# A fused embedding and attention kernel: 64-row parts of the query and key projection on two row tiles, and a layer norm's scaling moved ahead of the key copies

## The chip, the cores and the metric

One Trainium2 chip, one core of it. The metric is the device time of one execution in microseconds (us), the median of several runs. The engines are named as the profile names them: PE (TensorE matmul), PEld (its weight loads), DVE (VectorE), ACT (ScalarE), POOL (GpSimd), SP (SyncE, which issues most transfers).

## The reference, cut to what matters

Two token streams are made first: 64 image patches per image (shifted copies, layer norm over 3840 numbers, projection to 192) and 128 text tokens per sequence (embedding rows, layer norm, a trace update). Then one block runs on the 192 tokens of each of the 16 images:

```
h = h + attn(layernorm(h))           # 12 heads of 16, feature map of 32, then a projection
h = h + ffn(layernorm(h))            # int8 activations and weights, 192 -> 192

# attn, per head, on the normalised tokens x
q, k, v = x @ qkv_w.T                # 192 -> 3 * 192
kf = exp(k @ R - |k|^2 / 2)          # qf likewise from q
out = (qf @ (kf.T @ v)) / (qf @ sum(kf))
# ffn
x8 = clip(round(layernorm(h) / 0.02), -128, 127)
h + (x8 @ weight_t) * 0.0002 + bias
```

All of the attention is float32; only the ffn's matmuls take bf16 operands.

## The kernel before, in words

**Setup** (the first 105 us or so): loads, transposed weights, the patch and text embeddings. The transposed query and key weights are `wqkT_a` (the first 128 of the 192 input features on 128 partitions) and `wqkT_b` (the other 64, and a 65th row of zeros), each with three groups of 128 columns. A group is four heads: 64 columns of queries and 64 of keys. Both are filled by the ACT copies of a list called `EARLY` (L418).

**Steps.** The 16 images are taken as 8 pairs of 384 tokens. `steps` (L265) runs step s = 0 to 7; steps 2 to 6 are a loop on the engines. In step s three pairs are in work at once, and `on` says which parts exist:

- `on[0]`, pair s: transpose of the normalised rows into bank 6 (128 features) and bank 7 (64 features), ACT copies of them to `xT_a` and `xT_b` (65 rows, the last of ones), then the query and key projection, the values.
- `on[1]`, pair s-1: exponentials of keys and queries (banks 2 and 3 in turn), the product of keys and values, the attention.
- `on[2]`, pair s-2: output projection, second layer norm, quantised rows, ffn, rows out.

A tail after step 7 finishes the last two pairs.

**What sets the order.** Each engine runs its own instruction list, in the order of the code, and waits at semaphores written out by hand. On PE a step is: key logits, transposes of the attention rows, more logits, output projection, transposes of the new rows (`turn_rows(xn, ...)`), two query logits, the query and key projection, `weigh_values`, values, transposes of the quantised rows, `attend_texts`, `attend_patches`, ffn.

**The projection** goes group by group into banks 4, 5, 4 (L1364 to L1372). For group 2 PE waits until group 0 has been read out of bank 4 by DVE (`k_copied`) and ACT (`q_split`):

```python
for g in range(G):
    if g == 2:
        pe.wait_ge(k_copied, 3 * s + 1)
        pe.wait_ge(q_split, 3 * s + 1)
    sl = slice(g * 128, (g + 1) * 128)
    accumulate(bank[4 + g % 2][:, 0:PT],
               [(wqkT_a[:, sl], xT_a), (wqkT_b[:, sl], xT_b)]).then_inc(qk_mm, 1)
```

`accumulate` (its matmul is L1193) adds the product of 128 features and that of 65 rows in one bank. The profile counts two MATMULs for each of these float32 products. For each group ACT writes the squares of the queries (L513) and the queries (L514), and later the squares of the keys (L517, signals `k_squared`); DVE copies the keys (L952).

**DVE in a step**: add of the output projection (L936), statistics of the second layer norm (L940, L944), statistics of the next pair (L913, L916), the three key copies (L952), then `quantise`: the scaling of the second layer norm (L960, waits for POOL's reciprocal root `ln2_rstd`, L641), two rounding passes and the cast (L964 to L968, signals `q8_ready`), then `mask_products` (L894, L896, signals `kvm_ready`, which `attend_texts` waits for), then the normalised rows of the next pair (L925). POOL in a step: L639 and L641 for the second layer norm, L632 and L634 for the next pair's, then a bias add over 128x576 (L645).

Of the kernel before, what the change touches and what calls it, by code (L numbers as in the profile page):

```python
# [5 lines left out]
ALU = mybir.AluOpType  # L6
# [42 lines left out]
def early_fusion_embed(nc, x, x_txt, ln_weight, ln_bias, proj_weight, proj_bias, wte, W_proj, ln_w, ln_b,  # L49
                       W_val, W_out, trace0, qkv_w, att_proj_w, att_proj_b, rand_matrix, ffn_w, ffn_b, out):  # L50
    with ExitStack() as ctx:
# [3 lines left out]
        def sem(name):  # L55
            return ctx.enter_context(nc.semaphore(name))

        bank = [ctx.enter_context(nc.psum_tensor(f"bank{i}", [128, 512], F32)) for i in range(8)]

# [10 lines left out]
        wo_a, wo_b = sb("wo_a", [DA, D]), sb("wo_b", [DB, D])  # L70
        wqkT_a, wqkT_b = sb("wqkT_a", [DA, G * 128]), sb("wqkT_b", [DB + 1, G * 128])
        wvoT_a, wvoT_b = sb("wvoT_a", [DA, 2 * D]), sb("wvoT_b", [DB + 1, 2 * D])
# [74 lines left out]
        xn = cut(128, 3 * D).rearrange("p (t d) -> p t d", t=3)  # L147
        xT_a, xT_b = cut(DA, PT), cut(DB + 1, PT)
        Sq = cut(128, G * PT).rearrange("p (g n) -> p g n", g=G)
# [54 lines left out]
        xT_mm, b6_evac, b7_evac = sem("xT_mm"), sem("b6_evac"), sem("b7_evac")  # L204
        qk_mm, k_copied, k_squared, q_split = sem("qk_mm"), sem("k_copied"), sem("k_squared"), sem("q_split")
        lg_mm, exp_done = sem("lg_mm"), sem("exp_done")
# [104 lines left out]
        def norm_rows(eng, q):  # L311

            eng.wait_ge(norm3_ready, q + 1)
            eng.dma_start(nrow[q:6:3, :], norm3[:, q, :, :].rearrange("p v k -> p (v k)")).then_inc(ld["nrow"], 16)

        def tile_rows(t):
            return bank[t // 2][:, (t % 2) * D:(t % 2 + 1) * D]
# [86 lines left out]
        def _(act):  # L404
# [7 lines left out]
            for n, (what, src, dst) in enumerate(EARLY):  # L412
                act.wait_ge(wt_mm, n + 1)
                parts, cols = dst.shape
                if what == "tr0":
                    nc.scalar.mul(dst, bank[n % 2][0:parts, 0:cols], DECAY).then_inc(wt_evac, 1)
                else:
                    nc.scalar.copy(dst, bank[n % 2][0:parts, 0:cols]).then_inc(wt_evac, 1)  # L418

# [57 lines left out]
            def step(s, on):  # L477
# [21 lines left out]
                if on[0]:  # L499
                    act.wait_ge(xT_mm, 2 * s + 1)  # L500
                    nc.scalar.copy(xT_a, bank[6][:, 0:PT]).then_inc(b6_evac, 1)
                    act.wait_ge(xT_mm, 2 * s + 2)
                    nc.scalar.copy(xT_b[0:DB, :], bank[7][0:DB, 0:PT]).then_inc(b7_evac, 1)
                if on == (True, False, False):
# [160 lines left out]
        def _(dve):  # L665
# [24 lines left out]
            nc.vector.memset(ones[:, :], 1.0).then_inc(ones_ready, 1)  # L690
            nc.vector.memset(wqkT_b[DB:DB + 1, :], 0.0)
            nc.vector.memset(wvoT_b[DB:DB + 1, 0:D], 0.0)
# [192 lines left out]
            for i in range(2):  # L885
                nc.vector.memset(vp[i * NP:(i + 1) * NP, :, i, GD:GD + 1], 1.0)
            nc.vector.memset(xT_b[DB:DB + 1, :], 1.0)
            nc.vector.memset(oT_b[DB:DB + 1, :], 1.0).then_inc(const_ready, 1)
# [40 lines left out]
            def step(s, on):  # L929
# [27 lines left out]
                def quantise():  # L957
                    dve.wait_ge(ln2_rstd, s - 1)
                    for t in range(3):
                        ins = nc.vector.tensor_scalar(xn2[:, t * D:(t + 1) * D], Hp[:, t, :], mv2[:, t, 0:1],  # L960
                                                      rs2[:, t:t + 1], ALU.subtract, ALU.mult)
                    ins.then_inc(xn2_ready, 1)
                    dve.wait_ge(xn2_ready, s - 1)
# [128 lines left out]
        def _(pe):  # L1092
# [227 lines left out]
            def step(s, on):  # L1320
# [42 lines left out]
                if on[0]:  # L1363
                    pe.wait_ge(b6_evac, freed6(s, on, "v"))  # L1364
                    pe.wait_ge(b7_evac, freed(s, on, "v"))
                    for g in range(G):
                        if g == 2:
                            pe.wait_ge(k_copied, 3 * s + 1)
                            pe.wait_ge(q_split, 3 * s + 1)
                        sl = slice(g * 128, (g + 1) * 128)  # L1370
                        accumulate(bank[4 + g % 2][:, 0:PT],
                                   [(wqkT_a[:, sl], xT_a), (wqkT_b[:, sl], xT_b)]).then_inc(qk_mm, 1)  # L1372
                if on[1]:
# [4 lines left out]
                if on[0]:  # L1378
                    if first:
                        pe.wait_ge(tx_evac, PAIRS)  # L1380
                    else:
                        pe.wait_ge(rows_freed, freed(s, on, "v") - 1)
                    for t in range(3):
                        ins = accumulate(bank[t // 2][:, (t % 2) * D:(t % 2 + 1) * D],
                                         [(rows_of(xT_a, t), wvoT_a[:, 0:D]), (rows_of(xT_b, t), wvoT_b[:, 0:D])])
                    ins.then_inc(v_mm, 1)
# [7 lines left out]
                if on[1]:  # L1394
# [5 lines left out]
                    attend_texts()  # L1400
                    if on[0]:
                        pe.wait_ge(k_copied, 3 * s + 3)
                        pe.wait_ge(q_split, 3 * s + 3)
                    attend_patches()
# [91 lines left out]
```

## Time and profile before

| | before |
|---|---|
| device time, median of 3 runs | 282.36 us (281.91 to 286.06) |
| the profiled execution: device time, span | 279.43 us, 277.7 us |
| PE busy in the span | 239.4 us (86%) |
| DVE, ACT, POOL busy | 177.2, 124.5, 72.1 us |

A row of a timeline gives the start (us from the span's start), how long the merged run of equal instructions lasts, engine, line, operation, what is written and read, shapes and count; in brackets the idle time of the engine before it and who ended it. A matmul's recorded time holds its latency, so the pace of PE is read from start to start. The 277.7 us are the span of one profiled execution; sums are made against that execution.

### The profile page before, as it was taken

The numbers are of one execution on the slowest core, as the hardware profiler recorded it, in microseconds if no ns is written. First come the engines' busy times: TensorE is split into PE (matmuls) and PEld (weight loads), VectorE is DVE, ScalarE is ACT, GpSimd is POOL, SyncE is SP. The second block draws the span as 40 slices with busy tenths as digits, with TensorE's granted clock in tenths as the row PEclk, the third lists the DMA queues.
The fourth block names the chain that finished last, engine by engine and source line by source line (L and its number), as shares of the span: only waits on it lengthen the run. The fifth ranks groups of instructions, "written<-read, shape, count | busy, mean of one in ns | idle before, by whom it ended". The sixth has DMA issues, their size and how long they took to land.

```text
span 277.7 us, 4553 instructions
## 1 busy us (share of the span) xinstructions
PE 239.4 (86%) x1454; PEld 196.5 (71%) x1454; DVE 177.2 (64%) x523; ACT 124.5 (45%) x290; POOL 72.1 (26%) x110
## 2 busy tenths in 40 slices
PE   2557999709999999899999999999999999999631
PEld 1114787209899899586878969869789699698521
DVE  5995998739888964243548467477474664663682
ACT  1103635203644442487356655574566555743210
POOL 7778950000262040010113041050040310301240
PEclk9999999966999999999999999999999999999985
DMA  5999999940000001300000010100100101001012
GB/s 145 290 254 229 154 120 134 137 65 2 1 1 2 0 0 46 70 0 2 0 1 2 3 41 0 41 1 0 42 0 3 40 1 40 4 0 42 0 41 48
DMA packets 18136, 13.93 MB, mean 50 GB/s; under 512 B 3623, under 2 KB 17000, under 8 KB 18120
## 3 DMA queue, kind: packets, MB, share of 16 engines
q1 hardware_dynamic: 16422, 11.53, 22.9%
q0 software_dynamic: 864, 1.77, 2.9%
q10 hardware_dynamic: 834, 0.42, 0.6%
q8 instruction: 8, 0.13, 0.2%
q14 instruction: 8, 0.07, 0.1%
HBM read 10.53 MB, written 2.36 MB: 46 GB/s over the span
## 4 chain that ended last, share of the span: by engine, by line
PE 60%; SPq 17%; DVE 10%; issue 5%; DMA 4%; ACT 1%; POOL 0%; POOLq 0%; DVEq 0%
PE bank L1193 41%; SPq L365 11%; PE bank L1095 8%; PE bank L1187 5%; SPq L325 4%; PE bank L1292 3%; DMA xp<-in_x_dram 3%; PE bank L1289 2%; DVE junk L772 1%; DMA norm<-in_L_tok_ln_weight_dram 1%; DVE arena L901 1%; DVE arena L774 1%; SPq L332 1%; ACT arena L517 0%; DVE junk L841 0%
## 5 line engine op out<-in xcount | busy, mean ns | idle before, releaser
L1095 PE MATMUL bank<-ident,arena 128*128 128x128 f32 (+1 forms) x160 | 22.9, 284 | 12.7 <-DVE arena L774 9.4
L1095 PEld LDWEIGHTS bank<-ident,arena 128*128 128x128 f32 (+1 forms) x160 | 18.2, 136 | 16.5 <-issue 12.4
L952 DVE COPY arena<-bank 64x384 f32<-64x384 f32 x24 | 13.5, 561 | 18.8 <-PE bank L1193 18.3
L1193 PE MATMUL bank<-wvoT_a,arena 128*128 128x192 f32 x96 | 23.9, 330 | 0.0
L1193 PE MATMUL bank<-wvoT_b,arena 65*128 65x192 f32 x96 | 23.5, 325 | 0.0
L639 POOL TENSOR_SCALAR arena<-arena 128x3 f32<-128x3 f32 x6 | 1.4, 235 | 84.1 <-DVE arena L944 84.1
L1187 PE MATMUL bank<-wfT,arena 128*128 128x192 f32 x128 | 22.0, 327 | 0.0
L1187 PEld LDWEIGHTS bank<-wfT,arena 128*128 128x128 f32 x128 | 20.6, 190 | 0.0
L1193 PE MATMUL bank<-arena,wqkT_a 128*128 128x384 f32 x48 | 20.2, 501 | 0.1
L1193 PE MATMUL bank<-arena,wqkT_b 65*128 65x384 f32 x48 | 19.4, 485 | 0.0
L1193 PE MATMUL bank<-bdk,arena 128*128 128x128 f32 x144 | 19.1, 278 | 0.1
L592 POOL DMA_INDIRECT rows<-in_L_txt_wte_dram,idx x18 | 17.5, 971 | 5.4 <-issue 5.4
L1193 PE MATMUL bank<-arena 128*128 128x68 f32 (+1 forms) x144 | 18.0, 280 | 0.7 <-DVE arena L896 0.7
L1193 PEld LDWEIGHTS bank<-wvoT_a,arena 128*128 128x128 f32 x96 | 16.7, 190 | 2.1
L1193 PE MATMUL bank<-arena,bdq 128*128 128x384 f32 x48 | 18.1, 487 | 0.0
L1193 PEld LDWEIGHTS bank<-bdk,arena 128*128 128x128 f32 x144 | 17.3, 192 | 0.6 <-ACT arena L517 0.4
L936 DVE TENSOR_TENSOR rows<-bank,rows 128x384 f32 (+1 forms) x6 | 3.3, 558 | 22.2 <-PE bank L1193 22.2
L1193 PEld LDWEIGHTS bank<-arena 128*128 128x128 f32 x144 | 16.9, 192 | 0.9 <-DVE arena L896 0.9
L1193 PEld LDWEIGHTS bank<-wvoT_b,arena 65*128 65x128 f32 x96 | 16.9, 190 | 0.0
L513 ACT ACTIVATE arena<-bank 64x384 f32<-64x384 f32 x24 | 11.6, 482 | 10.1 <-PE bank L1193 10.0
L481 ACT ACTIVATE arena<-bank 128x384 f32<-128x384 f32 x21 | 10.3, 491 | 12.6 <-PE bank L1193 11.9
L1104 PE MATMUL bank<-arena,sel 6*128 6x480 bf16 x24 | 9.3, 498 | 6.4 <-DVE arena L713 4.2
(247 smaller groups left out, 540.2 us busy)
## 6 DMA issues: line engine op xcount, KB each, us to landing
arena<-n_L_tok_proj_weight_dram SPq DMA_DIRECT2D x6, 480.0 KB, 6.1
xp<-in_x_dram SPq DMA_DIRECT2D x18, 144.0 KB, 9.8
out_dram<-rows SPq DMA_DIRECT2D x7, 192.0 KB
out_dram<-rows SPq DMA_DIRECT2D x9, 96.0 KB
xp<-in_x_dram SPq DMA_DIRECT2D x6, 136.0 KB, 10.0
rows<-arena SPq DMA_DIRECT2D x16, 48.0 KB
wval<-in_L_txt_W_val_dram SPq DMA_DIRECT2D x1, 384.0 KB, 6.0
wp<-in_L_txt_W_proj_dram SPq DMA_DIRECT2D x1, 384.0 KB, 11.1
```

The lines of the kernel that those rows point to most:

```text
L325: sp.dma_start(dst, src).then_inc(ld[name], 16)
L365: sp.dma_start(xp4[h * B:(h + 1) * B, c, r0:r0 + y1 - y0, 1:1 + IMG], x[:, c, y0:y1, :]).then_inc(ldx[h], 16)
L481: nc.scalar.activation(kf[:, t, :], bank[2 + t % 2][:, 0:G * GM], ACT.Exp).then_inc(exp_done, 1)
L513: nc.scalar.activation(Sq[GD:128, g, :], z[0:GD, 0:PT], ACT.Square)
L592: pool.indirect_dma_start(tok[:, t, :], None, wte, bass.IndirectOffsetOnAxis(idx[:, t:t + 1], 0)).then_inc(ldtok[t], 16)
L952: nc.vector.tensor_copy(Sk[GD:128, g, :], z[GD:128, 0:PT]).then_inc(k_copied, 1)
L1095: return nc.tensor.transpose(dst, src, idt[lo:lo + n, lo:lo + n])
L1104: ins = nc.tensor.matmul(bank[rows_bank(n) + k][:, 0:KB], sel[:, which, :], nrow4[:, k, 16 * c:16 * c + 16, :], start=True, stop=True)
L1187: ins = nc.tensor.matmul(bank[4 + w % 2][:, 0:D], xcT[:, w % 2, j, :], wfT[:, j, :], start=(j == 0), stop=(j == PCH - 1))
L1193: ins = nc.tensor.matmul(dst, a, b, start=(n == 0), stop=(n == len(pairs) - 1))
L1289: nc.tensor.matmul(bank[6][:, c:c + 2 * (GD + 1)], kf[:, 0, f], vp[:, g].rearrange("p i n -> p (i n)"), start=True, stop=False)
L1292: ins = nc.tensor.matmul(bank[6][:, c + i * (GD + 1):c + (i + 1) * (GD + 1)], kf[:, 1 + i, f], vt[:, i, g, :], start=False, stop=(i == 1))
```

## The change

- The 64 features on `wqkT_b` and `xT_b` are written twice, on partitions 0 to 63 and 64 to 127: one more ACT copy in setup (behind L418) and one more in each step (ahead of L503). The 65th row of `wqkT_b` and its memset go; the row of ones of `xT_b` goes too (the values still read 65 rows of it, against a weight row of zeros).
- The projection issues all 128-row products first, then all 64-row products. Groups 0 and 1 go to banks 4 and 5, group 2 in two halves of 192 tokens to banks 2 and 3 (one tensor `banks23` now). In the 64-row part group 0 uses partitions 0 to 63 and group 1 partitions 64 to 127 (two row tiles), and so do the two halves of group 2.
- The wait for bank 4 goes. Before group 2 PE waits for `exp_done` 6s (banks 2 and 3 read by the previous pair's exponentials). `qk_mm` becomes three semaphores. `attend_patches` no longer waits for group 2's readers.
- On DVE the scaling of the second layer norm (L960) is moved ahead of the key copies.

```diff
-        wqkT_a, wqkT_b = sb("wqkT_a", [DA, G * 128]), sb("wqkT_b", [DB + 1, G * 128])
+        wqkT_a, wqkT_b = sb("wqkT_a", [DA, G * 128]), sb("wqkT_b", [2 * DB, G * 128])
...
+                    if n == 1:
+                        nc.scalar.copy(wqkT_b[DB:2 * DB, :], bank[n % 2][0:DB, 0:cols])
                     nc.scalar.copy(dst, bank[n % 2][0:parts, 0:cols]).then_inc(wt_evac, 1)
...
                     act.wait_ge(xT_mm, 2 * s + 2)
+                    nc.scalar.copy(xT_b[DB:2 * DB, :], bank[7][0:DB, 0:PT])
                     nc.scalar.copy(xT_b[0:DB, :], bank[7][0:DB, 0:PT]).then_inc(b7_evac, 1)
...
-                            act.wait_ge(qk_mm, 3 * s + g + 1)
-                            z = bank[4 + g % 2]
-                            nc.scalar.activation(Sq[GD:128, g, :], z[0:GD, 0:PT], ACT.Square)
-                            nc.scalar.copy(Sq[0:GD, g, :], z[0:GD, 0:PT]).then_inc(q_split, 1)
+                            act.wait_ge(qk_mm[g], (1 + g // 2) * (s + 1))
+                            z = qk_sums(g, 0, GD)
+                            nc.scalar.activation(halves(Sq[GD:128, g, :]), z, ACT.Square)
+                            nc.scalar.copy(halves(Sq[0:GD, g, :]), z).then_inc(q_split, 1)
...
                 if on[2] and more(s):
                     pair_stats(s + 1)
+                if on[2]:
+                    dve.wait_ge(ln2_rstd, s - 1)
+                    for t in range(3):
+                        ins = nc.vector.tensor_scalar(xn2[:, t * D:(t + 1) * D], Hp[:, t, :], mv2[:, t, 0:1],
+                                                      rs2[:, t:t + 1], ALU.subtract, ALU.mult)
+                    ins.then_inc(xn2_ready, 1)
                 if on[0]:
                     for g in range(G):
-                        dve.wait_ge(qk_mm, 3 * s + g + 1)
-                        z = bank[4 + g % 2]
-                        nc.vector.tensor_copy(Sk[GD:128, g, :], z[GD:128, 0:PT]).then_inc(k_copied, 1)
+                        dve.wait_ge(qk_mm[g], (1 + g // 2) * (s + 1))
+                        nc.vector.tensor_copy(halves(Sk[GD:128, g, :]), qk_sums(g, GD, 128)).then_inc(k_copied, 1)
...
                     pe.wait_ge(b6_evac, freed6(s, on, "v"))
+                    for g in range(2):
+                        nc.tensor.matmul(bank[4 + g][:, 0:PT], wqkT_a[:, g * 128:(g + 1) * 128], xT_a,
+                                         start=True, stop=False)
+                    if on[1]:
+                        pe.wait_ge(exp_done, 6 * s)
+                    for i in range(2):
+                        nc.tensor.matmul(bank[2 + i][:, 0:TOK], wqkT_a[:, 256:384], xT_a[:, i * TOK:(i + 1) * TOK],
+                                         start=True, stop=False)
                     pe.wait_ge(b7_evac, freed(s, on, "v"))
-                    for g in range(G):
...
+                    for g in range(2):
+                        own = slice(g * DB, (g + 1) * DB)
+                        nc.tensor.matmul(bank[4 + g][:, 0:PT], wqkT_b[own, g * 128:(g + 1) * 128], xT_b[own, :],
+                                         start=False, stop=True).then_inc(qk_mm[g], 1)
+                    for i in range(2):
+                        own = slice(i * DB, (i + 1) * DB)
+                        nc.tensor.matmul(bank[2 + i][:, 0:TOK], wqkT_b[own, 256:384],
+                                         xT_b[own, i * TOK:(i + 1) * TOK], start=False, stop=True).then_inc(qk_mm[2], 1)
```

`halves` views 384 columns as 2 x 192; `qk_sums(g, lo, hi)` gives rows lo to hi of a group's sums (banks 4 and 5, or both halves in `banks23`).

## Rows read from the trace of the kernel before

**Rows 1.** The chain that ended last, share of the span by line (page, part 4).

```profile
PE bank L1193 41%; SPq L365 11%; PE bank L1095 8%; PE bank L1187 5%; SPq L325 4%; PE bank L1292 3%; DMA xp<-in_x_dram 3%; PE bank L1289 2%; DVE junk L772 1%; DMA norm<-in_L_tok_ln_weight_dram 1%; DVE arena L901 1%; DVE arena L774 1%; SPq L332 1%; ACT arena L517 0%; DVE junk L841 0%
```

**Rows 2.** Busy time by engine, 140 to 250 us, with granted PE clock.

```profile
140.00:250.00 110.00, 109.77 (x715) 92.01 (x714) 67.39 (x213) 62.99 (x149) 20.48 (x28) 1.00 0.05 14
```

**Rows 3.** Timeline of PE in step 5.

```profile
199.66 0.81 PE L1193 MATMUL bank<-arena,wqkT_a 128*128 128x384 f32 x2
...
202.42 0.91 PE L1193 MATMUL bank<-arena,wqkT_a 128*128 128x384 f32 x2
203.17 0.81 PE L1193 MATMUL bank<-arena,wqkT_b 65*128 65x384 f32 x2
203.82 0.39 PE L1289 MATMUL bank<-arena 128*128 128x130 f32 x2
...
207.79 0.50 PE L1095 MATMUL bank<-identb,q 128*128 128x128 bf16 x6
```

**Rows 4.** Timeline of PE in setup: full transposes, 6-row matmuls, full matmuls.

```profile
36.84 1.04 PE L1095 MATMUL bank<-ident,rows 128*128 128x128 f32 x8
37.81 0.58 PE L1104 MATMUL bank<-arena,sel 6*128 6x480 bf16 x2
38.32 0.59 PE L1152 MATMUL bank<-rows 128*128 128x192 f32 x2
38.75 0.49 PE L1153 MATMUL bank<-rows 128*65 128x192 f32 x2
```

**Rows 5.** Timeline of PE, 64-row transposes: until 68.84 us, then until 69.03.

```profile
68.54 0.52 PE L1095 MATMUL bank<-ident,wf_b 64*128 64x64 f32 x5
...
68.54 0.71 PE L1095 MATMUL bank<-ident,wf_b 64*128 64x64 f32 x11
```

**Rows 6.** Timeline of ACT in step 5.

```profile
198.62 0.47 ACT L503 COPY arena<-bank 64x384 f32<-64x384 f32 x1
...
199.86 0.49 ACT L486 ACTIVATE arena<-bank 128x384 f32<-128x384 f32 x1 [0.15 <-PE bank L1193]
```

**Rows 7.** Timeline of DVE in step 5.

```profile
204.02 0.56 DVE L952 COPY arena<-bank 64x384 f32<-64x384 f32 x1 [1.01 <-PE bank L1193]
204.61 0.96 DVE L960 TENSOR_SCALAR arena<-rows,arena 128x192 f32 x3
...
207.56 0.18 DVE L896 TENSOR_TENSOR arena<-bank,headmask 128x24 f32<-128x24 f32 x1
```

**Rows 8.** Timeline of POOL in step 5 and, last row, in step 7.

```profile
200.87 0.88 POOL L641 TENSOR_TENSOR arena<-arena,half 128x3 f32<-128x3 f32 x1
...
203.14 1.40 POOL L645 TENSOR_TENSOR arena<-rows,fbias 128x576 f32<-128x576 f32 x1
...
238.67 1.40 POOL L645 TENSOR_TENSOR arena<-rows,fbias 128x576 f32<-128x576 f32 x1
```

**Rows 9.** Timeline of PE in step 0.

```profile
114.78 0.81 PE L1193 MATMUL bank<-arena,wqkT_a 128*128 128x384 f32 x2
...
118.75 0.49 PE L1193 MATMUL bank<-wvoT_a,arena 128*128 128x192 f32 x2
```

**Rows 10.** Timeline of ACT in step 0.

```profile
116.27 0.48 ACT L513 ACTIVATE arena<-bank 64x384 f32<-64x384 f32 x1 [0.81 <-PE bank L1193]
...
117.56 0.48 ACT L513 ACTIVATE arena<-bank 64x384 f32<-64x384 f32 x1 [0.33 <-PE bank L1193]
```

**Rows 11.** Timeline of PEld, the first key logits of step 1.

```profile
120.95 0.19 PEld L1193 LDWEIGHTS bank<-bdk,arena 128*128 128x128 f32 x1 [0.38 <-ACT arena L517]
```

**Rows 12.** Timeline of DVE in setup, the text rows' scaling.

```profile
27.46 2.40 DVE L743 TENSOR_SCALAR rows<-rows,tmv,trs 128x192 f32<-128x192 f32 x4 [1.93 <-POOL trs L604]
...
32.50 1.22 DVE L743 TENSOR_SCALAR rows<-rows,tmv,trs 128x192 f32<-128x192 f32 x4
```

**Rows 13.** Timeline of POOL in the same stretch.

```profile
27.39 1.78 POOL L608 MEMSET mult<- 128x972 f32 x2
...
33.05 1.04 POOL L604 TENSOR_TENSOR trs<-tve,half 128x4 f32<-128x4 f32 x1
```

More of the change, by code:

```diff
@@ L56, in sem @@
             return ctx.enter_context(nc.semaphore(name))
-        bank = [ctx.enter_context(nc.psum_tensor(f"bank{i}", [128, 512], F32)) for i in range(8)]
+        low = [ctx.enter_context(nc.psum_tensor(f"bank{i}", [128, 512], F32)) for i in range(2)]
+        banks23 = ctx.enter_context(nc.psum_tensor("banks23", [128, 1024], F32))
+        high = [ctx.enter_context(nc.psum_tensor(f"bank{i}", [128, 512], F32)) for i in range(4, 8)]
+        bank = low + [banks23[:, 0:512], banks23[:, 512:1024]] + high
         ident = sb("ident", [128, 128])
@@ L147, in early_fusion_embed @@
         xn = cut(128, 3 * D).rearrange("p (t d) -> p t d", t=3)
-        xT_a, xT_b = cut(DA, PT), cut(DB + 1, PT)
+        xT_a, xT_b = cut(DA, PT), cut(2 * DB, PT)
         Sq = cut(128, G * PT).rearrange("p (g n) -> p g n", g=G)
@@ L204, in early_fusion_embed @@
         xT_mm, b6_evac, b7_evac = sem("xT_mm"), sem("b6_evac"), sem("b7_evac")
-        qk_mm, k_copied, k_squared, q_split = sem("qk_mm"), sem("k_copied"), sem("k_squared"), sem("q_split")
+        qk_mm = [sem(f"qk_mm{g}") for g in range(G)]
+        k_copied, k_squared, q_split = sem("k_copied"), sem("k_squared"), sem("q_split")
         lg_mm, exp_done = sem("lg_mm"), sem("exp_done")
@@ L314, in norm_rows, with halves, qk_sums @@
             eng.dma_start(nrow[q:6:3, :], norm3[:, q, :, :].rearrange("p v k -> p (v k)")).then_inc(ld["nrow"], 16)
+        def halves(t):
+            return t.rearrange("p (i n) -> p i n", i=2)
+        def qk_sums(g, lo, hi):
+            if g < 2:
+                return halves(bank[4 + g][lo:hi, 0:PT])
+            return halves(banks23[lo:hi, :])[:, :, 0:TOK]
         def tile_rows(t):
@@ L690, in _ @@
             nc.vector.memset(ones[:, :], 1.0).then_inc(ones_ready, 1)
-            nc.vector.memset(wqkT_b[DB:DB + 1, :], 0.0)
             nc.vector.memset(wvoT_b[DB:DB + 1, 0:D], 0.0)
@@ L886, in _ @@
                 nc.vector.memset(vp[i * NP:(i + 1) * NP, :, i, GD:GD + 1], 1.0)
-            nc.vector.memset(xT_b[DB:DB + 1, :], 1.0)
             nc.vector.memset(oT_b[DB:DB + 1, :], 1.0).then_inc(const_ready, 1)
@@ L957, in quantise @@
                 def quantise():
[L958 to L962, printed above, removed]
                     dve.wait_ge(xn2_ready, s - 1)
@@ L1364, in step @@
                     pe.wait_ge(b6_evac, freed6(s, on, "v"))
-                    pe.wait_ge(b7_evac, freed(s, on, "v"))
-                    for g in range(G):
[L1367 to L1372, printed above, removed]
+                    for g in range(2):
[6 more added lines that the diff above has]
+                                         start=True, stop=False)
+                    pe.wait_ge(b7_evac, freed(s, on, "v"))
+                    for g in range(2):
[6 more added lines that the diff above has]
+                                         xT_b[own, i * TOK:(i + 1) * TOK], start=False, stop=True).then_inc(qk_mm[2], 1)
                 if on[1]:
@@ L1384, in step @@
                         ins = accumulate(bank[t // 2][:, (t % 2) * D:(t % 2 + 1) * D],
-                                         [(rows_of(xT_a, t), wvoT_a[:, 0:D]), (rows_of(xT_b, t), wvoT_b[:, 0:D])])
+                                         [(rows_of(xT_a, t), wvoT_a[:, 0:D]),
+                                          (rows_of(xT_b[0:DB + 1, :], t), wvoT_b[:, 0:D])])
                     ins.then_inc(v_mm, 1)
@@ L1400, in step @@
                     attend_texts()
-                    if on[0]:
-                        pe.wait_ge(k_copied, 3 * s + 3)
-                        pe.wait_ge(q_split, 3 * s + 3)
                     attend_patches()
```

## The prediction

> **What bounds the kernel now.** I read the chain of waits first: by line, most of it is PE's own work, the products of L1193 above all, with the load issues of setup (SPq) behind it [rows 1]. Then busy time by stage: between 140 and 250 us PE is busy 109.77 of 110 us at a granted clock of 1.00, against 67.39 for DVE and 62.99 for ACT [rows 2]. So in steps 2 to 6 every us taken from PE's list is a us of the kernel, as long as no other engine comes late for it. Then the timeline of one step on PE. The query and key projection runs from 199.66 to 203.82, 4.16 us [rows 3]. A 384-column product (two MATMULs) takes 0.65 (203.17 to 203.82); six make 3.90. The missing 0.26 lies at group 2: its first product takes 0.75 (202.42 to 203.17), 0.10 of which is the restart after a wait, when weights can't be loaded ahead, and the rest is the wait for bank 4.
>
> **The projection, part by part.** The 128-row products stay: two of 0.65 and two halves that make a third, 1.95. The 64-row products of groups 0 and 1 are to run side by side, and so are group 2's halves: 0.65 + 0.33 = 0.98, where they took 1.95 one after the other. The wait goes, with its 0.26.
>
> Against that stand two changes between full and 64-row operation in every projection. The nearest rows are setup's 6-row matmuls between full ones [rows 4]. Eight transposes start at 36.84 at a pace of 0.11 ((1.04 - 0.27)/7, with 0.27 for the record of one), so the 6-row matmul could start at 37.72 and starts at 37.81: 0.09. On the way back the first product of 192 columns takes 0.43 (38.32 to 38.75) where half of 0.65 is due: 0.10 for the restart. I take 0.09 + 0.10 for each way, 0.40 for both. Ends: 0.20 if restarts alone show, 0.60 if each way costs half as much again. So 1.95 + 0.98 + 0.40 = 3.33.
>
> Do two row tiles run side by side? Setup has transposes that answer [rows 5]: 16 of 64 rows, eight on partitions 0 to 63, then eight on 64 to 127. In the first 0.30 us five start; in the next 0.19, six do. At the first pace three would have. So the second eight began before the first were through, and two ran at once. I take full overlap, though nothing here shows it for float32 products; the other end is none (a rival).
>
> By steps, with the sum against the profiled execution (279.43, span 277.7):
> - Steps 2 to 6: 4.16 - 3.33 = 0.83 each, five times: -4.2.
> - Step 1 has the same products without most of the wait, as step 0 (114.78 to 118.75, 3.97 [rows 9]): -0.64.
> - Step 0 gets longer. PE waits there for ACT: the key logits start at 120.95, released by the squares of the keys [rows 11]. Before, ACT starts on group 0 at 116.27 and needs 4.68 to that release, 0.33 of it a wait for group 1 [rows 10], so 4.35 of work. Now group 0 is ready only after all 128-row products: 114.78 + 1.95 + 0.20 + 0.65 + 0.20 (from a product's end to ACT, as from 114.78 + 1.30 to 116.27) = 117.78; plus 4.35 is 122.13. That is +1.2. In later steps the same squares have several us to spare.
> - Step 7: -0.64 on PE, but given back on DVE (below): 0.
>
> Sum: -3.6.
>
> **The other parts.** ACT's second copy of 64 features (0.47, starts at 198.62 [rows 6]) pushes the exponentials of the queries. The last one starts at 199.86, after a short wait for PE; pushed by a whole 0.4 it ends at 200.75. PE now waits for it ahead of group 2, at 199.66 + 1.30 = 200.96: hidden, by 0.2. ACT's squares and copies start at 202.66 and end at 207.0; the values' products end at 207.79 - 0.83 = 206.96, so ACT is just free for the copies behind them. If it is late by 0.2, that is 1 us over five steps. The copy in setup and the two memsets that go lie under the loads: zero, at most 0.5 either way.
>
> The moved scaling on DVE (three instructions, 0.96 [rows 7]) adds a wait for POOL's root, which ends at 201.75 [rows 8]. Queued behind it are the key copies. The scaling runs to about 202.9, the copies (0.60 each by 204.02 to 204.61) to 204.7, against 204.6 before. From there the rounding and masking need what is left of 204.61 to 207.74 [rows 7] without the scaling, 2.1: to 206.8. PE wants the masked products after 206.96 and six short transposes, at 207.3. Left where it was, the masking would end at 207.6 (copies from 202.66, scaling behind them) and hold PE up by 0.3; so this move costs nothing and guards the other. POOL's queue keeps its order.
>
> In step 7 there is no next pair, and POOL's bias add starts right behind the root, at 238.67, for 1.40 [rows 8]. A scaling of this kind was stretched by POOL work in setup: four took 2.40 beside two memsets of 1.78 together, against 1.22 beside POOL's power operation [rows 12, 13]. If the scaling waits for the end of the add, at 240.07, DVE is about 1.1 late and PE 0.7. That is the 0.7 that I take from step 7.
>
> **Rivals.**
> 1. *Matmuls start in the order of the list.* Group 0's two MATMULs come ahead of group 1's, so the first of group 1 would start with the second of group 0; the 64-row part takes 1.30 in place of 0.98. That is 0.32 less in each of steps 1 to 6: -1.7 in all, 280.6. Setup's transposes speak against it [rows 5]: with starts in order the eight transposes of the first tile would all start at the first pace. For it: that is a stretch of short transposes, not of long products. The Trainium skill, "TensorE: Matmul & The Clock Gate", Part 3, states this rule, that matmuls start and end in strict order; by it the time would be the 280.6, and the transposes [rows 5] do not agree. Chance 0.20.
> 2. *No overlap: the row tiles run one after the other.* The part takes 1.95 and the projection 4.30: 0.13 more than before in each step with the wait, 0.33 in steps 1 and 7. With step 0 that is +2.5: 284.9, slower. It decides from where the 64-row part takes more than about 1.5. The same transposes speak against it [rows 5]. It is also the case that the change doesn't do what it says. Chance 0.09.
> 3. *POOL holds up the scaling in every step.* If DVE's scaling is not through when POOL's add starts (203.14 [rows 8]), it ends near 204.9 rather than 202.9; the masked products come at 208.8 for 207.3, and each of five steps loses 1.5: +7.5 - 3.6 = +3.9, 286.3, slower. It decides from a scaling that ends later than 203.14, and costs from 203.3 on. Against it: the four scalings beside POOL's power operation took 1.22 in all [rows 12, 13], so the next pair's root, which lies between, shouldn't block, and 0.2 us are left. The Trainium skill, "SBUF — State Buffer", section "SBUF: two separate sides", has DVE and POOL share a port pair as an exclusive lock held for a whole instruction; by it the power operation would block too and the time would be 286.3. The memset rows agree, the power rows don't. Chance 0.09.
>
> **How the numbers follow.** The likeliest case, 0.62: full overlap, -3.6. The median of the runs, 282.36, lies 2.9 above the profiled execution; against it the forecast is 278.7 (275.8 in a run like the profiled one). Its own range is 276.6 (0.20 for the switches, seven times, and no loss in step 7) to 280.1 (0.60 for them). The range takes in rival 1, the 1 us of an ACT that is late and half of what runs of one kernel differ by: 275.8 to 281.8; left out are rivals 2 and 3. About what a measurement of this kernel can tell is 2%, 5.6 us, so faster means below 276.7. Only the good end of the first case reaches it: 0.16. Slower means above 288.0: rivals 2 or 3 with more, 0.05. Within: 0.79.
>
> **What would show it.** In the changed profile: the projection taking 3.3 in place of 4.16 in steps 2 to 6; the 64-row MATMULs of groups 0 and 1 starting within a few hundredths of each other and the part taking about 1.0; a gap or a long first record on both sides of it; the key logits of step 1 waiting for ACT 1.2 later; PE at `attend_texts` waiting for nothing in the loop. The prediction is wrong if those MATMULs start 0.3 apart (rival 1) or 0.65 apart (rival 2), if DVE's scaling takes over 1.3 in the loop (rival 3), or if PE waits for ACT or DVE in each step.

## The result, and the profile after

| | before | after |
|---|---|---|
| median of the runs compared | 282.23 us (279.9 to 286.06, 10 runs) | 278.09 us (272.29 to 280.36, 10 runs) |
| the same again, on another chip | 282.65 us (276.35 to 287.12, 23 runs) | 278.06 us (274.7 to 280.26, 6 runs) |
| the profiled execution: device time, span | 279.43, 277.7 us | 281.71, 280.0 us |

The first comparison gives a ratio of 0.9715, 95% interval [0.9652, 0.9779]; the second gives 0.9873 [0.9745, 1.0]. A ratio is formed from the runs within 1.5% of a kernel's fastest: in the first comparison these are three of the changed kernel (272.29, 274.52, 274.87; mean 273.89) and nine of the kernel before (mean 281.91). The medians agree with each other: 4.1 and 4.6 us less. The profiled execution of after, however, took longer than that of before, so its whole span can't be compared. Its stages can.

The stage table is read from PE's timelines. Setup ends where step 0's projection starts. "To logits" goes from there to the first key logits of step 1, "logits" from those to step 1's projection; the next columns go from projection to projection; the last is step 7 with the tail.

| kernel | setup | to logits | logits | step 1 | steps 2 to 6 | step 7, tail |
|---|---|---|---|---|---|---|
| before | 114.78 | 6.17 | 4.96 | 18.00 | 92.83 | 40.95 |
| before, run again | 115.50 | 6.17 | 4.96 | 17.99 | 92.84 | 40.97 |
| after | 119.85 | 7.35 | 6.34 | 17.33 | 88.53 | 40.57 |
| after, run again | 118.35 | 7.36 | 6.34 | 17.33 | 88.53 | 40.61 |

From step 0's projection to the end it is 162.91 before and 160.12 after, 2.8 less, and each stage behind setup repeats within 0.04. Setup doesn't repeat: 0.7 and 1.5 apart for one and the same kernel.

The chain of waits of after, by line, which answers [rows 1]:

```profile
PE bank L1208 20%; SPq L379 12%; PE banks L1208 12%; PE bank L1110 8%; PE bank L1202 5%; DMA xp<-in_x_dram 4%; SPq L339 4%; PE bank L1381 4%; PE bank L1307 3%; PE bank L1304 3%; PE bank L1391 2%; PE banks L1386 2%; DVE junk L788 1%; SPq L346 1%; DMA norm<-in_L_tok_ln_weight_dram 1%
```

PE's products are now spread over several lines, and the issues and transfers of the images (SPq L379, DMA xp) have gone from 14% to 16%: that is setup.

Busy time by stretch of after (columns: stretch, its length, then busy time and count of PE, PEld, DVE, ACT, POOL, then PE's granted clock, DMA share and GB/s): steps 2 to 6, as [rows 2]; then "to logits", "logits" and a part of the latter.

```profile
150.87:239.40 88.53, 88.38 (x621) 76.79 (x620) 57.79 (x186) 55.10 (x132) 18.23 (x25) 1.00 0.06 17
119.85:127.20 7.35, 5.42 (x29) 3.89 (x28) 2.70 (x9) 4.76 (x12) 1.12 (x2) 1.00 0.12 27
127.20:133.54 6.34, 6.34 (x31) 5.50 (x31) 0.96 (x3) 4.19 (x12) 0.00 (x0) 0.73 0.00 0
127.46:130.87 3.41, 3.41 (x18) 3.41 (x18) 0.86 (x3) 1.74 (x5) 0.00 (x0) 0.50 0.00 0
```

Steps 2 to 6 are still PE from end to end (88.38 of 88.53). The third and fourth row show what was not forecast: behind the wait of step 0, PE runs for 3.41 us at half the clock, its level of 1.2 GHz.

The timeline of PE in a loop step of after, which answers [rows 3]:

```profile
204.03 1.45 PE L1381 MATMUL bank<-arena,wqkT_a 128*128 128x384 f32 x4
205.32 0.81 PE L1386 MATMUL banks<-arena,wqkT_a 128*128 128x192 f32 x4
206.06 0.92 PE L1391 MATMUL bank<-arena,wqkT_b 64*128 64x384 f32 x4
206.81 0.49 PE L1395 MATMUL banks<-arena,wqkT_b 64*128 64x192 f32 x4
207.24 0.49 PE L1304 MATMUL bank<-arena 128*128 128x130 f32 x2
207.56 0.56 PE L1307 MATMUL bank<-arena 128*128 128x65 f32 x4
...
211.31 0.50 PE L1110 MATMUL bank<-identb,q 128*128 128x128 bf16 x6
211.65 2.25 PE L1208 MATMUL bank<-arena 128*128 128x68 f32 x18
```

The 128-row products end at 204.03 + 1.95 = 205.98, and the first 64-row MATMUL starts at 206.06: 0.08 for the switch. The 64-row parts of groups 0 and 1 take 0.75 to the halves' start, 0.10 of it the restart; the halves 0.33; then the switch back, 207.24 - 206.81 - 0.33 = 0.10, and a first record of `weigh_values` of 0.49 in place of 0.39 [rows 3]. In all 3.21 + 0.10 = 3.31. PE waits for nothing at `attend_texts` (211.65).

The same stretch, cut to 206.04 to 206.30:

```profile
206.06 0.59 PE L1391 MATMUL bank<-arena,wqkT_b 64*128 64x384 f32 x2
```

Two of the four MATMULs have started by 206.30, and the two together last 0.59, with single records of 0.48 to 0.59: they start within about a tenth of each other. Two MATMULs one behind the other start 0.32 apart (0.65 for a product). So both row tiles work at once.

Step 0 on PE and on ACT, which answer [rows 9 to 11], and ACT's last exponentials of the loop step, which answer the end of [rows 6]:

```profile
124.79 0.49 PE L1208 MATMUL bank<-wvoT_b,arena 65*128 65x192 f32 x2
127.20 3.91 PE L1208 MATMUL banks<-bdk,arena 128*128 128x128 f32 x18 [1.93 <-ACT arena L534]
```

```profile
122.83 0.48 ACT L530 ACTIVATE arena<-bank 64x384 f32<-64x384 f32 x1 [2.30 <-PE bank L1391]
...
126.22 0.93 ACT L534 ACTIVATE arena<-arena 64x384 f32<-64x384 f32 x2
...
203.97 0.86 ACT L502 ACTIVATE arena<-banks 128x384 f32<-128x384 f32 x2
```

ACT starts 2.98 behind the projection (122.83 - 119.85; the forecast had 3.00) and PE gets its key logits 1.18 later than before. In the loop the exponentials end at 204.83, 0.49 ahead of group 2's first product (205.32).

DVE in a loop step and in step 7, and POOL's bias add in both, which answer [rows 7, 8]:

```profile
206.16 0.96 DVE L966 TENSOR_SCALAR arena<-rows,arena 128x192 f32 x3
207.15 1.03 DVE L972 COPY arena<-bank 64x384 f32<-64x384 f32 x2
...
210.77 0.18 DVE L911 TENSOR_TENSOR arena<-bank,headmask 128x24 f32<-128x24 f32 x1
...
241.39 2.03 DVE L966 TENSOR_SCALAR arena<-rows,arena 128x192 f32<-128x192 f32 x3 [1.43 <-POOL arena L658]
```

```profile
206.71 0.88 POOL L651 TENSOR_TENSOR arena<-arena,half 128x3 f32<-128x3 f32 x1
207.56 1.40 POOL L662 TENSOR_TENSOR arena<-rows,fbias 128x576 f32<-128x576 f32 x1
...
241.33 1.40 POOL L662 TENSOR_TENSOR arena<-rows,fbias 128x576 f32<-128x576 f32 x1
```

In the loop the end of the scaling lies beside POOL's power operation (from 206.71) and it takes the 0.96 of before; in step 7 it lies beside the add and takes 2.03.

### The profile page after: what moved, and what is told of

The parts are those of the page before. It is cut to its first block, busy times and chain, and to the rows that moved or that the text cites. A ratio compares the mean times of both kernels' runs of the same rounds, so it can differ in the third digit from the quotient of the medians.

```text
span 280.0 us, 4586 instructions
## 1 busy us (share of the span) xinstructions
PE 235.2 (84%) x1486; PEld 197.2 (70%) x1486; DVE 176.9 (63%) x521; ACT 128.2 (46%) x299; POOL 72.2 (26%) x110
## 4 chain that ended last, share of the span: by engine, by line
PE 60%; SPq 17%; DVE 9%; DMA 5%; issue 5%; ACT 2%; POOL 0%; POOLq 0%; DVEq 0%
PE bank L1208 20%; SPq L379 12%; PE banks L1208 12%; PE bank L1110 8%; PE bank L1202 5%; DMA xp<-in_x_dram 4%; SPq L339 4%; PE bank L1381 4%; PE bank L1307 3%; PE bank L1304 3%; PE bank L1391 2%; PE banks L1386 2%; DVE junk L788 1%; SPq L346 1%; DMA norm<-in_L_tok_ln_weight_dram 1%
## 5 line engine op out<-in xcount | busy, mean ns | idle before, releaser
L1208 PE MATMUL banks<-bdk,arena 128*128 128x128 f32 x144 | 20.4, 293 | 1.9 <-ACT arena L534 1.9
L1208 PEld LDWEIGHTS banks<-bdk,arena 128*128 128x128 f32 x144 | 18.9, 207 | 2.2 <-ACT arena L534 2.2
L1208 PE MATMUL banks<-arena,bdq 128*128 128x384 f32 x48 | 18.1, 487 | 0.0
L788 DVE CUSTOM_DVE_ANT_0 junk<-xp,mult 128x972 f32<-128x972 f32 x8 | 9.3, 1168 | 13.2 <-DMA xp<-in_x_dram 13.0
L972 DVE COPY arena<-bank 64x384 f32<-64x384 f32 x16 | 8.3, 557 | 13.5 <-PE bank L1391 13.3
L497 ACT ACTIVATE arena<-banks 128x384 f32<-128x384 f32 x21 | 10.3, 490 | 13.9 <-PE banks L1208 13.3
L641 POOL TENSOR_SCALAR pve<-pvar 128x1 f32<-128x1 f32 x8 | 1.8, 223 | 55.8 <-DVE pvar L857 55.8
L530 ACT ACTIVATE arena<-bank 64x384 f32<-64x384 f32 x16 | 7.7, 482 | 17.7 <-PE bank L1391 17.5
L468 ACT COPY arena<-bank 128x512 f32<-128x512 f32 x16 | 8.6, 583 | 15.6 <-PE bank L1110 15.4
```

What stands on the lines that cost most here:

```text
L468: nc.scalar.copy(xcT[:, w % 2, 4 * k:4 * k + 4, :].rearrange("p c n -> p (c n)"), bank[6 + k][:, :]).then_inc(px_evac, 1)
L497: nc.scalar.activation(kf[:, t, :], bank[2 + t % 2][:, 0:G * GM], ACT.Exp).then_inc(exp_done, 1)
L788: link(nc.vector.tensor_tensor_reduce(junk3, win, mult3, -1.0 / PK, 0.0, ALU.mult, ALU.add, nmu[:, w:w + 1]))
L1208: ins = nc.tensor.matmul(dst, a, b, start=(n == 0), stop=(n == len(pairs) - 1))
```

## The experiments

**After, again, and before, again.** Both kernels unchanged, for the scatter of their stages.

> The changed kernel once more. Theory S (the steps give 4.2 us, less 1.4 where the clock falls in step 0; the rest of the ratio 0.9715 is the chance length of the image loads in setup): from the first MATMUL of the projection in step 0 to the last instruction 158.8 us if the clock stays at 1.00 there, 160.2 if it falls (before: 162.9); ratio to before 0.98 to 0.99; the length of setup (first projection at 114.78 before, 119.85 after) moves by some us from one profile to the next, whatever the kernel. Theory R (the change itself gives about 8 us): that stretch is 155 us or less, or setup itself is shorter by some us; ratio 0.975 or less.

> The kernel before, a second profile. Theory S: the stretch from the first projection to the end is 162.9 again (steps 2 to 6: 92.8), while the start of that projection lies anywhere from 112 to 120. Rival (the steps differ from execution to execution as well): the stretch differs by over 1 us without a change of the granted clock.

Measured: the table and the second comparison above; before, one run, 280.18 us. All stages behind setup repeat. What differs in setup is the wait for the images: PE stands still until DVE has normalised the first patches, DVE until the images are there. The first transposes behind it, for after and for before run again:

```profile
67.27 1.09 PE L1110 MATMUL bank<-ident,arena 128*128 128x128 f32 x4 [15.13 <-DVE arena L790]
```

```profile
63.72 1.94 PE L1095 MATMUL bank<-ident,arena 128*128 128x128 f32 x8 [12.17 <-DVE arena L774]
```

Over all eight profiles with whole images (the two kernels twice each, and four of the variants below) this start lies between 61.95 and 67.57. In each of them it comes 2.34 to 2.35 behind the landing of the last image load (59.60 to 65.23), and from it to the end of setup it is 51.7 to 52.6, whatever the kernel. So it is the landing of the images that moves the end of setup, from 113.92 to 119.85. That is more than the change is worth. Why the loads land later in one execution than in another is open.

**Both halves on one row tile.** The 64-row parts stay behind the 128-row products, but all use partitions 0 to 63.

```diff
-                        own = slice(g * DB, (g + 1) * DB)
+                        own = slice(0, DB)
...
-                        own = slice(i * DB, (i + 1) * DB)
+                        own = slice(0, DB)
```

> The changed kernel with all 64-row products on partitions 0 to 63, so on one row tile; the second copies are still made. Theory S (overlap of two row tiles is the gain): the 64-row part takes 1.95 in place of 0.98, the projection 4.2, which is +0.97 in steps 1 to 6, +0.5 to +0.8 in step 7, nothing in step 0: the stretch from the first projection to the end is 6.5 longer than in the changed kernel, 166 to 167. Rival (the gain is the missing wait for bank 4 and the moved scaling): no more than 2 us longer.

Measured: 284.82 us (282.6 to 288.13, 6 runs), ratio 1.0146 [1.0018, 1.0274]; steps 2 to 6 take 93.36, and from step 0's projection to the end it is 166.83. Its PE in a loop step:

```profile
200.66 1.45 PE L1381 MATMUL bank<-arena,wqkT_a 128*128 128x384 f32 x4
201.95 0.81 PE L1386 MATMUL banks<-arena,wqkT_a 128*128 128x192 f32 x4
202.69 1.55 PE L1391 MATMUL bank<-arena,wqkT_b 64*128 64x384 f32 x4
204.09 0.81 PE L1395 MATMUL banks<-arena,wqkT_b 64*128 64x192 f32 x4
204.82 0.49 PE L1304 MATMUL bank<-arena 128*128 128x130 f32 x2
```

The part of groups 0 and 1 takes 1.40 (202.69 to 204.09) for 0.75, the halves 0.64 for 0.33. The second row tile is worth (93.36 - 88.53)/5 = 0.97 per step, the 4.30 - 3.33 of the forecast, and without it the change is slower than before by about what rival 2 said (2.2 us by the medians, 2.5 there). By the profiles it is 3.9 slower (166.83 for 162.91); 2.0 of that lies in step 7 and the tail (42.94 for 40.95), where 3.41 us from 264.35 on ran at half clock. So without the overlap nothing of the gain is left.

**The scaling left where it was.** The changed kernel, with the scaling of the second layer norm behind the key copies again.

```diff
-                if on[2]:
-                    dve.wait_ge(ln2_rstd, s - 1)
-                    for t in range(3):
...
                 def quantise():
+                    dve.wait_ge(ln2_rstd, s - 1)
+                    for t in range(3):
...
```

> The changed kernel with the scaling of the second layer norm back behind the key copies. Theory S: DVE's masked products come about 0.8 later in steps 2 to 6, of which PE feels 0.2 to 0.4 at attend_texts: 1 to 2 us longer in all; step 7 loses its stretched scaling (2.03) and gains at most 0.2. Rival (the move costs nothing and gives nothing): within 0.5 us. Rival (the move is a large part of the gain): 4 us longer.

Measured: 281.07 us (276.73 to 283.98, 12 runs), ratio 0.996 [0.9881, 1.0039]; steps 2 to 6 take 90.55, 0.40 more per step than after. PE and DVE in a loop step, and the stretch of the logits behind step 0:

```profile
210.47 0.50 PE L1109 MATMUL bank<-identb,q 128*128 128x128 bf16 x6
211.19 2.27 PE L1207 MATMUL bank<-arena 128*128 128x68 f32 x18 [0.22 <-DVE arena L911]
```

```profile
207.71 1.07 DVE L974 TENSOR_SCALAR arena<-rows,arena 128x192 f32 x3
...
210.77 0.18 DVE L911 TENSOR_TENSOR arena<-bank,headmask 128x24 f32<-128x24 f32 x1
```

```profile
126.59:131.48 4.89, 4.89 (x31) 3.95 (x32) 0.96 (x3) 4.14 (x12) 0.00 (x0) 1.00 0.00 0
```

The masked products end 0.22 after PE wants them, and `attend_texts` starts 0.72 behind the transposes for 0.34 in after. The forecast had 0.3 per step for this; it is 0.40, or 2.0 us: of the 4.30 that the whole change saves in steps 2 to 6, 2.28 are left without the move. In step 0 PE waits 1.93 here too, and yet the clock stays at 1.00 behind it.

**The scaling moved alone.** The kernel before, with only the move on DVE.

```diff
                     pair_stats(s + 1)
+                if on[2]:
+                    dve.wait_ge(ln2_rstd, s - 1)
+                    for t in range(3):
...
                 def quantise():
-                    dve.wait_ge(ln2_rstd, s - 1)
-                    for t in range(3):
...
```

> The kernel before with one part of the change alone: the scaling of the second layer norm ahead of the key copies on DVE. Theory (it only guards): steps 2 to 6 stay at 92.8 us, with PE's 0.26 at group 2 as before or up to 0.2 longer, since bank 4 is read after the scaling; in step 7 the scaling takes about 2.0 beside POOL's add. Rival (it gains by itself): steps 2 to 6 take 90.8 or less, 2.0 being what it was worth in the changed kernel. Rival (it holds bank 4): PE waits 0.5 or more at group 2 in each step, steps 2 to 6 over 95.

Measured: 288.9 us in one run; steps 2 to 6 take 97.70, (97.70 - 92.83)/5 = 0.97 more per step. The rival that it holds bank 4 was right. PE and DVE in a loop step, and in step 7:

```profile
203.67 0.81 PE L1194 MATMUL bank<-arena,wqkT_b 65*128 65x384 f32 x2
205.47 0.91 PE L1194 MATMUL bank<-arena,wqkT_a 128*128 128x384 f32 x2 [0.99 <-DVE arena L958]
...
245.43 0.91 PE L1194 MATMUL bank<-arena,wqkT_a 128*128 128x384 f32 x2 [1.92 <-DVE arena L958]
```

```profile
203.86 0.96 DVE L951 TENSOR_SCALAR arena<-rows,arena 128x192 f32 x3
204.85 1.03 DVE L958 COPY arena<-bank 64x384 f32<-64x384 f32 x2
...
242.75 2.03 DVE L951 TENSOR_SCALAR arena<-rows,arena 128x192 f32<-128x192 f32 x3 [1.43 <-POOL arena L641]
```

DVE reads group 0 out of bank 4 only behind the scaling, and PE stands 0.99 ahead of group 2. In step 7, where the scaling takes 2.03, it stands 1.92. So the move costs 0.97 per step with the banks of before and saves 0.40 with the new ones, where group 2 goes to banks 2 and 3 and doesn't wait for these copies.

**Most of the images left out.** Both kernels with one row of 17 or 18 of each image slice loaded, to take the scatter out of setup. The rest of the image is left out: in place of the four memsets of its border, DVE sets all of `xp` to zero (not in the cut below).

```diff
-                    sp.dma_start(xp4[h * B:(h + 1) * B, c, r0:r0 + y1 - y0, 1:1 + IMG],
-                                 x[:, c, y0:y1, :]).then_inc(ldx[h], 16)
+                    sp.dma_start(xp4[h * B:(h + 1) * B, c, r0:r0 + 1, 1:1 + IMG],
+                                 x[:, c, y0:y0 + 1, :]).then_inc(ldx[h], 16)
```

> The kernel before with one image row in 17 or 18 loaded and the others set to zero (left out: most of the image, so the patch embeddings are not those of the reference). The image loads end setup, and they are what differs from one execution to the next; without most of them the spread of the times should fall from some 8 us to 3 or less. The stretch from the first projection to the end should be the 162.9 of the kernel before. It is the partner of the next two runs.

> The changed kernel with the same image rows left out. Theory S: it is 4.2 us faster than its partner where the clock keeps 1.00 in step 0, 2.8 where it falls: 2.8 to 4.2 in the medians, and the first projection starts within 0.5 us of the partner's, since the change has nothing that setup waits for. Theory R (the change gives 8 us, part of it in setup): 6 us or more between the medians.

Measured on one chip: 275.41 us (273.76 to 276.93, 6 runs) and 271.61 us (270.46 to 274.7, 6 runs), 3.8 less or 1.4%. The two profiles are 3.2 apart: setup takes 109.75 and 109.39, the rest 162.92 and 160.16, as with whole images. The medians overstate the difference: three runs of the kernel before lie below 274.5 and three above 276.3, while four of the changed kernel lie below 272 and two above 274. The lower ones differ by 2.9 on average, the upper ones by 2.2. The changed kernel in the stretches of the logits, the half clock, and steps 2 to 6:

```profile
116.75:123.09 6.34, 6.34 (x30) 5.33 (x31) 0.96 (x3) 4.19 (x12) 0.00 (x0) 0.73 0.00 0
117.42:120.83 3.41, 3.41 (x17) 3.11 (x16) 0.44 (x2) 1.77 (x5) 0.00 (x0) 0.50 0.00 0
140.42:228.95 88.53, 88.40 (x621) 76.77 (x620) 58.03 (x187) 55.12 (x132) 18.26 (x25) 1.00 0.06 17
```

The stretch at half clock is there again. All six runs of the changed kernel have a mean clock of 0.961 to 0.971, five of the six of the kernel before 0.977.

**The idle time of step 0 filled.** As the last, with three products behind the values whose sums nobody reads.

```diff
+                    if first:
+                        for _ in range(3):
+                            nc.tensor.matmul(bank[6][:, 0:PT], wqkT_a[:, 0:128], xT_a, start=True, stop=True)
```

> The changed kernel with one of 17 or 18 rows of every image slice loaded (the rest of the images is zero), and in step 0 three more products of 384 columns into bank 6 behind the values, whose sums nobody reads. They take 3 x 0.65 = 1.95 us, as long as PE idles there for the squares of the keys (1.93). Theory (the idle time is what drops the granted clock): the stretch of 3.41 us at half clock behind the key logits of step 1 is gone, k-logits to the second projection takes 4.9 to 5.0 instead of 6.35, from the first projection to the end it takes 158.8 instead of 160.16, and the median is 1.4 under that of the same kernel without them (271.61 there). Rival (the clock falls there for another reason, or later for the same one): the stretch stays or moves, and the median stays at 271.6.

Measured: 271.57 us (270.31 to 274.39, 6 runs). Step 0 and the logits:

```profile
109.84:117.19 7.35, 7.35 (x35) 4.97 (x34) 2.71 (x9) 4.76 (x12) 1.12 (x2) 1.00 0.12 27
117.19:122.07 4.88, 4.88 (x31) 3.94 (x31) 0.96 (x3) 4.13 (x12) 0.00 (x0) 1.00 0.00 0
```

With PE busy in all of the 7.35 us the clock stays at 1.00 and the logits take 4.88 for 6.34. From step 0's projection on it is 158.73 for 160.16. That fits that the idle time costs these 1.4 us, but one profile doesn't show it: with the scaling left where it was the clock stayed up behind the same idle time. The median did not follow (271.57 for 271.61), but the two come from different chips, on which the kernel before has medians of 280.39 and 281.91 (11 runs each). Three of the six runs have a mean clock of 0.980 or more, the others 0.963 to 0.969. Where the clock fell in those is open, as they left no trace.

**Queries of step 0 on DVE, POOL's add later in step 7.** In step 0 DVE copies the queries, so ACT gets to the squares of the keys sooner; in step 7 POOL's add waits for DVE's scaling.

```diff
-                            nc.scalar.activation(halves(Sq[GD:128, g, :]), z, ACT.Square)
-                            nc.scalar.copy(halves(Sq[0:GD, g, :]), z).then_inc(q_split, 1)
+                            ins = nc.scalar.activation(halves(Sq[GD:128, g, :]), z, ACT.Square)
+                            if not on[1]:
+                                ins.then_inc(q0_squared, 1)
+                            else:
+                                nc.scalar.copy(halves(Sq[0:GD, g, :]), z).then_inc(q_split, 1)
...
+                    if not more(s):
+                        pool.wait_ge(xn2_ready, s - 1)
...
+                    if not on[1]:
+                        for g in range(G):
+                            dve.wait_ge(q0_squared, g + 1)
+                            nc.vector.tensor_copy(halves(Sq[0:GD, g, :]), qk_sums(g, 0, GD)).then_inc(q_split, 1)
```

> The changed kernel with two repairs: in step 0 DVE, not ACT, copies the queries behind the keys, so ACT has three instructions less; in step 7 POOL's bias add waits until DVE's scaling is done. Theory S: the key logits of step 1 start 6.1 after the start of step 0's projection instead of 7.35, PE's gap there falls from 1.93 to 0.9, and if it is the gap that drops the clock, the granted clock stays 1.00 there (1.4 more); the scaling of step 7 takes 1.0 instead of 2.03 and PE's 0.18 at attend_texts goes. In all 1.4 to 2.8 us less than the changed kernel in the stretch from the first projection, so 157.3. Rival (the clock falls anyway, or ACT is not what PE waits for): less than 1 us.

Measured: 277.85 us (270.8 to 280.37, 13 runs), ratio 0.9751 [0.9651, 0.9851]. PE in step 0 and 1, DVE in step 7:

```profile
125.05 2.42 PE L1218 MATMUL banks<-bdk,arena 128*128 128x128 f32 x18 [0.71 <-DVE arena L982]
...
128.82 0.87 PE L1120 MATMUL bank<-ident,arena 128*128 128x128 f32 x6 [0.70 <-DVE arena L946]
```

```profile
238.68 0.96 DVE L972 TENSOR_SCALAR arena<-rows,arena 128x192 f32<-128x192 f32 x3 [1.43 <-POOL arena L662]
```

The wait of 1.93 is now 0.71, and no stretch of step 0 or 1 runs at half clock: to logits 6.14, logits 5.78. But the copies make DVE late with the next pair's rows, which gives 0.70 back, and the tail takes 41.96 for 40.57, with more of it at half clock. From step 0's projection on it is 159.73, 0.4 less than after, where 1.4 to 2.8 less were expected. The same with the images left out:

> The changed kernel with both repairs (queries of step 0 copied by DVE, POOL's add in step 7 behind the scaling) and the same image rows left out. Theory S: 1.2 to 2.8 us faster than the changed kernel without the image, 5.5 to 6.9 faster than the kernel before without it. Rival (what is won in step 0 is lost again, as the clock falls somewhere else): 0 to 1 us.

Measured: 269.46 us (268.98 to 273.1, 7 runs), 2.1 under the 271.61 of after and 5.9 under the 275.41 of before, both without most of the images on the same chip. By these medians it is the best version, though its trace accounts for 0.4 of the 2.1 only, and with whole images its median is 0.2 under that of after (277.85 for 278.06). The profiled run is the longest of the seven (273.1), and its setup takes 111.60.

**POOL's add alone.** The changed kernel without most of the images, with the wait of POOL's add alone.

```diff
+                    if not more(s):
+                        pool.wait_ge(xn2_ready, s - 1)
```

> The changed kernel with the same part of the images left out, and POOL's bias add of step 7 waiting until DVE has scaled the second layer norm. Theory (DVE's scaling is held by the add in step 7): DVE's scaling there takes 1.0 instead of 2.03, PE no longer waits 0.18 at attend_texts, step 7 from projection to ffn takes 9.7 instead of 9.92, and the median is 0.2 less (271.4). Rival (forecast: a loss of 0.7 in step 7): 0.7 less, 270.9. Rival (the scaling is long for another reason): it still takes 2.0.

Measured, on the chip of the run with the idle time filled: 271.96 us (270.18 to 274.2, 6 runs). DVE's scaling in step 7:

```profile
230.40 0.96 DVE L965 TENSOR_SCALAR arena<-rows,arena 128x192 f32<-128x192 f32 x3 [1.43 <-POOL arena L658]
```

From 2.03 to 0.96, so it was POOL's add that stretched it. Step 7 with the tail takes 40.39 for 40.59: 0.2, where the forecast had booked 0.7. A median of six runs doesn't show so little.

## Why the prediction was right or wrong

The time, 278.09, is 0.6 from the forecast of 278.7, and the mechanism in the steps was right. That the time came so near is in part luck: the stages of the profiles give -2.8 where the forecast had -3.6, and the medians differ by -4.1. The ratio, 0.9715, is more than twice as far from 1 as the forecast's 1.3%. Point by point:

- **The projection, 4.16 to 3.33.** Measured 3.31, the switches 0.08 to 0.10 each and a restart of 0.10 behind each, as taken from setup's 6-row matmuls [rows 4]. Steps 2 to 6: forecast -4.2, measured -4.30. Step 1: -0.64 and -0.67.
- **Full overlap.** Right, and rivals 1 and 2 fall: the two row tiles' MATMULs start together. The rule of the Trainium skill ("TensorE: Matmul & The Clock Gate", Part 3) that matmuls start and end in strict order does not agree with the row at 206.06. On one row tile the part takes 1.40 and the steps take rival 2's time.
- **Step 0, +1.2.** The wait was right (+1.18). What this term of the sum left out is the clock: behind 1.93 us of idle time PE ran 3.41 us at half clock and lost another 6.34 - 4.96 = 1.38. So in this profile the term is +2.56 and not +1.2. In the one profile with that time filled the clock stayed up.
- **The moved scaling: costs nothing and guards.** Right with the new banks (0.40 per step, 0.3 forecast), and only with them: alone it costs 0.97 per step.
- **ACT's second copy: hidden by 0.2.** Hidden by 0.49 in the loop.
- **Step 7: 0.** The lock came as forecast, but PE was held 0.2 and not 0.7, so step 7 and the tail gain 0.38.
- **Rival 3.** In the loop the scaling is not stretched beside the power operation (0.96), in step 7 it is beside the add (2.03). The Trainium skill ("SBUF — State Buffer", section "SBUF: two separate sides") has a POOL operation and some operations of DVE share a port pair as an exclusive lock, held for a whole instruction. If the scaling is one of these, that agrees with the second row and not with the first.

The sum from step 0's projection on is 1.18 + 1.38 - 0.67 - 4.30 - 0.38 = -2.8, against -3.6; the difference is the clock in step 0, partly made up by step 7.

The step that failed is setup, booked as "zero, at most 0.5 either way", with only "half of what runs of one kernel differ by" for its scatter. (Its range is narrower than what it takes in: rival 1's 280.6, the 1 us of ACT and 2.1 for that half add up to 283.7, and the range ends at 281.8.) What the runs showed in its place: with whole images the setups of the eight profiles differ by up to 6 us, and the runs of the changed kernel by 8, where the three runs that the forecast went by differ by 4. A ratio of few runs takes over that scatter, and the 0.16 for "faster" left it out. An estimate for the runs without a trace is the span of each less the stretch behind setup (162.9 before, 160.1 after, within 0.1 in the profiles of one kernel; where the clock doesn't fall in step 0 it would be 1.4 less after, and the setup 1.4 more). The three runs behind the 0.9715 then have setups of 110.5 to 113.0, the other seven of that comparison 115.2 to 118.5. The nine runs of the kernel before average about 117 (281.91, less some 1.8 from span to time, less 162.9). The mean clock fits on the whole: 0.958 to 0.971 in the three, 0.944 to 0.960 in the others, and in the profiles a longer setup has more time at half clock (10.24 us of it in the one of 113.92, 17.07 in that of 119.85). But none of the three left a trace, so it is argued and not shown.

Does the change lengthen or shorten setup? With most of the images left out it went from 109.75 to 109.39, 109.84, 108.95 and 111.60 in four profiles. The eight profiles with whole images could be read as a cost: four of the five with the new projection have setups of 118.35 to 119.85, the three with the old one 113.92 to 115.50. Against that, the fifth (one row tile) has 114.07, and by the same estimate the 23 runs of the kernel before in the second comparison have setups of 111.6 to 122.5 (median 118.1), the six of the changed kernel 112.9 to 118.4 (median 116.2). So the long setups are not the changed kernel's own, and its mean change may well be zero. Repeated, the ratio is 0.9873, and 0.986 by the medians without most of the images: near the forecast's 1.3%. The 1.3 and 1.8 us between the -2.8 of the profiles and the -4.1 and -4.6 of the medians stay unexplained; by the estimate they lie in setup and are within what it scatters.

## What to carry to other kernels

Two products of 64 rows on two row tiles took the time of one here (0.65 apart from the restart, 1.30 on one tile). That pays if the switches to and from them (0.2 each with the restart) are paid once for several of them and the banks they write are free by then. A reorder that gathers them delays the first result, so look at the stage without cover: there the wait costs its own length (1.18 here) and may cost the clock on top (another 1.4 where it fell). Where one instruction is moved ahead as a guard, ask what is queued behind it: the same move that saves 0.40 per step here costs 0.97 where a bank waits behind it.

## What the runs showed of the hardware

- The granted clock fell to half in four of the five profiles in which PE idled 1.93 us ahead of the key logits and none of its work was put there (not in that with the scaling left behind), and again in step 7 of the kernel with the scaling moved alone, behind 1.92 us of idle time (for 6.83 us). It did not behind the 0.71 and 0.70 of the DVE variant in step 0 and 1, nor behind five waits of 0.99 in the loop.
- Three DVE operations of 0.96 us in all were not lengthened by POOL's power operation over 128x3 beside the last of them, and were more than doubled by POOL's add over 128x576 (2.03, and 0.96 again with the add behind them).
